# Layer 0 cross attention: the negated row maxima are put into the score banks by ScalarE, and three products accumulate onto them

## The chip, the cores and the metric

The kernel runs on one core of a Trainium2 chip. The metric is the device time of one execution in microseconds (us). A core has five engines that run at the same time, each through its own list of instructions in order, and that wait for one another on semaphores: TensorE (PE in the profile, with its weight loads as PEld), VectorE (DVE), ScalarE (ACT), GpSimd (POOL) and SyncE (SP). TensorE writes its products into PSUM, which has eight banks of 512 four-byte columns for each of 128 partitions; VectorE and ScalarE can read and write PSUM too.

## The reference, cut to what matters

The program computes four layers, each of an attention, a cross attention and a feed-forward part. The change lies in the cross attention of layer 0 alone:

```
q  = ln_lat @ Wq                                  # 2 x 1024 rows
kv = concatenate([xn, ln_lat], axis=1) @ Wkv      # 77 context rows and 1024 rows per batch
k, v = split(kv, 2, axis=-1)                      # 16 heads of 64
weight = einsum('bhld,bhnd->bhln', q * scale, k * scale)
weight = where(full_mask, weight, neg)
weight = softmax(weight.astype(float32), axis=-1)
out = einsum('bhln,bhnd->bhld', weight, v)
```

The softmax is exp(score - maximum of its row) divided by the sum of these, so each query's maximum over the 1101 keys is wanted before its exponentials are made.

## The kernel before, in words

The stage is the function `stage_l0_xattn`. It works on 16 pairs of heads, one after another (8 for each of the 2 batch items; `u` counts them), and for each pair on two halves of 512 queries (`q`, two to a pair). The two heads of a pair lie in the lower and the upper 64 partitions, so that two matmuls of 64 rows, one for each head, run beside each other; in the profile they are one row "x2".

The scores are made transposed: keys on partitions, 512 queries on columns. For each query half there are nine **slots** `n`: eight tiles of 128 keys and one of the 77 context keys. The function `scores(n)` fills two PSUM banks (one for each head; slots alternate between banks 0, 1 and 2, 3) with four products for each head: the high part of k times the high part of q, low times high, high times low (L897), and a fourth (L894) of a matrix of ones with `mrows`, a tile in which one row for each head holds the negated maxima, so that the maximum is subtracted from every row of the bank. ScalarE's `probabilities(n)` (L1012) takes the exponential of each bank into SBUF and so frees the bank. TensorE's `values(n)` (L907) multiplies it with v into bank 4. GpSimd (L873, L870) adds the exponentials up for the sums.

The maxima come from a second, plainer pass that runs ahead of the slots: `maxima(q, i)` makes, with queries on partitions, the product of the high parts alone in **pieces** of 512 keys (L920), or, for the piece of the context keys, eight small products of 78 columns (L924). VectorE reduces each piece to a column of maxima (L1074; the context piece takes a masked addition, L1078, and a reduction, L1081). When the nine pieces of a query half are in, VectorE writes `nm` (L1091, the function `negated`), TensorE transposes it ("turn", L948), and ScalarE copies it, negated, to `mrows` (L1032).

Order is written out by hand. A **cycle** `m` is two slots, and nine cycles make a head pair; this text calls them cycle 0 to cycle 8. In each cycle TensorE does: the first piece of maxima, slot 2m, slot 2m+1, the second piece of maxima, `values` of the two slots of the cycle before, and then what `others_in` lists for this cycle. These others are the next pair's q and k (L964) in cycles 0, 1 and 6, v (L955) in cycles 3, 4 and 7 (in 3, 4, 7 of every other pair and 3, 7 of the rest), turns in cycles 3 and 7, the sums (L935) in 2 and 6, and the output product y (L943) in 2 and 5. Pairs that have v in cycle 4 are called even here, the rest odd. ScalarE does in each cycle the exponentials of slot 2m and 2m+1, between or after them in cycles 5 and 0 a copy of bank 4 (L1019), and then the copies of the others. VectorE does the reductions of the first piece, then what is late from the cycle before, then those of the second piece, and then the rest.

What is late is the low part of k or q: ScalarE copies the high part out of PSUM (L1040), and VectorE makes the low part from the bank and the high part (L1102). For the last k or q of a cycle VectorE does this in the next cycle, after the first piece's reductions (`late_in`).

Pieces of maxima and all others share the three banks 5, 6 and 7 in turn, in the order in which TensorE fills them. With the last other of a cycle in one of the three banks, the first piece of the next cycle takes the two other banks, and the second piece begins with the bank of that last other. So in cycles 1, 2 and 7, which follow a cycle that ends with a k or q, the second piece of maxima waits until VectorE has made that low part. The pieces run `LEAD` = 11 pieces ahead of the slots.

VectorE also makes the reciprocals of the sums (L1116) into a tile `rec`, and the scaled output `oT` (L1125), a query half's in cycles 7 and 8 or 3 and 4.

Of the kernel before, what the change touches and what calls it, by code (L numbers as in the profile page):

```python
# [601 lines left out]
def stage_l0_xattn(g, ws, wH, ctx_rows, mask_row, mask_col, g1, b1, g2, b2, Wo):  # L602
# [12 lines left out]
    with ExitStack() as ctx:  # L615
# [130 lines left out]
        nm, mrows = sb("nm", [P, TC, P]), sb("mrows", [P, 2, CH], F32R)  # L746
# [4 lines left out]
        oraw, sums, rec, oT = sb("oraw", [P, 2, CH]), sb("sums", [P, CH]), sb("rec", [P, CH]), sb("oT", [P, 2, CH])  # L751
# [6 lines left out]
        CYCLES, VALUE_STEPS, LEAD = Q * NT9 // 2, 5, 11  # L758
# [12 lines left out]
        def maxima_in(m):  # L771
            return PIECES[2 * m + LEAD:2 * m + LEAD + 2]

# [14 lines left out]
        def full_in(m):  # L788

            if m == CYCLES:  # L790
# [7 lines left out]
                    3: [("turn", 2 * u + 1, 0)] + ahead_v,  # L798
# [12 lines left out]
        opened = [("k", 0, i) for i in range(3)] + [("q", 0, 0)]  # L811
# [3 lines left out]
        everything = opened + between + [("turn", 0, 0)] + [o for m in range(CYCLES) for o in others_in(m)] + tail  # L815
# [7 lines left out]
        first = [(f"m{q}_{i}_{a}", 2 * (n % 2) + a) for n, (q, i) in enumerate(early + ahead[:1]) for a in range(HN)]  # L823
        fills = first + fills
        fills += [(misc[o], next(turning)) for o in opened + between]
        for piece in ahead[1:]:
            fills += pair_of(piece)
        fills.append((misc["turn", 0, 0], next(turning)))
        for m in range(CYCLES):
            for piece in maxima_in(m)[:1]:  # L830
                fills += pair_of(piece)
            for piece in maxima_in(m)[1:]:
                fills += pair_of(piece)
            fills += [(misc[o], next(turning)) for o in others_in(m)]
# [19 lines left out]
        spread, rooted = g.ev("ln_variance", 1), g.ev("ln_root", 1)  # L854
        inverted, scaled = g.ev("inverted", Q), g.ev("heads_scaled", Q)
        with nc.Block() as block:
# [19 lines left out]
            def _(pe):  # L876
                SIDE = (slice(0, HD), slice(HD, P))

                def scores(n):
                    q, t = divmod(n, NT9)  # L880
                    u, cc = divmod(q, 2)
                    if t == 0:
                        pe.wait_ge(*bk.read(misc["turn", q, 0], 0))
                        if cc == 0:
                            pe.wait_ge(*bk.read(misc["k", u, 2], 0))
                        pe.wait_ge(*bk.read(misc["q", u, cc], 0))
                    keys, at = slice(t * P, t * P + keys_of(t)), slice(cc * CH, (cc + 1) * CH)
                    for a in range(HN):
                        pe.wait_ge(*bk.free(f"s{n}_{a}", 0))
                    for i, (k, x) in enumerate(((kH, qH), (kL, qH), (kH, qL), (None, None))):  # L890
                        for a in range(HN):
                            out = g.bk(bk.bank[f"s{n}_{a}"])[0:keys_of(t), :]
                            if k is None:
                                pe.matmul(out, ones_r[SIDE[a], 0:keys_of(t)], mrows[SIDE[a], q % 2, :], start=False, stop=True)\  # L894
# [3203 lines left out]
```

## Time and profile before

| what | value |
|---|---|
| time, median of 3 runs | 3140.56 us (3136.22 to 3142.24) |
| the profiled execution's own time | 3142.39 us |
| its span (first to last instruction) | 3140.6 us |
| the cycles of this stage within the span | from about 202 us to about 1122 us |
| TensorE busy over the whole span | 2820.8 us, 90% |
| ScalarE busy over the whole span | 1440.1 us, 46% |

The profile's rows give the start of an instruction or of a merged run of them from the span's start, how long it took, the engine, the line of the kernel and the tiles written and read; a bracket at the end gives how long the engine sat idle before it and what released it. A run "x2" has begun with its first and ends with its last instruction. TensorE's matmuls overlap, so what counts there is the distance from one start to the next.

### The profile page before, as it was taken

To read this page: it belongs to the slowest core of one execution; us is meant where nothing else is said; L and a number is where in the kernel's file an instruction comes from. 1 tells how busy PE (TensorE), PEld (TensorE's weight loads), DVE (VectorE), ACT (ScalarE), POOL (GpSimd) and SP (SyncE) were. 2 spreads that over 40 slices of the span, in tenths; PEclk is the share of its full clock that TensorE was granted. 3 is DMA by queue.
4 is the path that set the end of the run, shared out by engine and by line. 5 is a ranking of instruction groups with operands and counts; after the bars stand their busy time and mean duration, and the time that the engine had idled before them with its cause. 6 is when DMAs were issued, how large, how long until landed. Compare 5 with 4: busy or idle time off the path is not lost. (4 is left out here: it accounts for less than half of the span.)

```text
span 3140.6 us, 49850 instructions
## 1 busy us (share of the span) xinstructions
PE 2820.8 (90%) x18998; PEld 1986.5 (63%) x18998; DVE 1892.4 (60%) x3088; ACT 1440.1 (46%) x2409; POOL 1207.9 (38%) x1003
## 2 busy tenths in 40 slices
PE   7979999999999979999998695999687888799877
PEld 6755555555555558888884564999565566444455
DVE  5656666666666653224228775565547758777675
ACT  4334444444444443324324373767432644455664
POOL 0047667667667730000005341566134312222232
PEclk9989999999999989999999896999899899899989
DMA  3000000000000012112100005777300000000010
GB/s 101 17 1 1 1 1 1 1 1 1 1 1 1 1 30 61 48 31 64 47 19 22 23 1 177 213 195 196 107 1 3 18 11 1 2 2 1 1 35 27
DMA packets 108693, 115.09 MB, mean 37 GB/s; under 512 B 13875, under 2 KB 93773, under 8 KB 108461
## 3 DMA queue, kind: packets, MB, share of 16 engines
q1 hardware_dynamic: 94733, 98.18, 10.0%
q0 software_dynamic: 7488, 9.48, 1.6%
q10 hardware_dynamic: 6240, 4.26, 0.4%
q8 instruction: 155, 2.54, 0.3%
q14 instruction: 77, 0.63, 0.1%
HBM read 101.34 MB, written 11.47 MB: 36 GB/s over the span
## 5 line engine op out<-in xcount | busy, mean ns | idle before, releaser
L873 POOL TENSOR_TENSOR ws<-ws 128x512 f32<-128x512 f32 (+1 forms) x448 | 566.1, 1295 | 232.4 <-ACT ws L1012 231.9
L1074 DVE TENSOR_REDUCE mxa<-ps 128x1 f32<-128x512 f32 x512 | 327.0, 684 | 178.9 <-PE ps L920 178.8
L1012 ACT ACTIVATE ws<-ps 128x512 f32<-128x512 f32 x512 | 267.6, 601 | 202.2 <-PE ps L894 185.3
L907 PE MATMUL ps<-ws,v 128*64 128x512 f32 (+1 forms) x1152 | 281.5, 605 | 0.7 <-ACT oraw L1019 0.7
L1288 POOL TENSOR_TENSOR x<-x,ys 128x256 f32<-128x256 f32 x16 | 11.8, 738 | 507.2 <-DVE ys L1499 507.2
L3857 ACT ACTIVATE pT<-ps 128x1024 f32<-128x1024 f32 (+1 forms) x192 | 150.0, 812 | 104.7 <-PE ps L3772 104.5
L3870 DVE TENSOR_REDUCE mx<-ps 128x2 f32<-128x1024 f32 (+1 forms) x192 | 175.3, 952 | 35.7 <-PE ps L3758 30.2
L1943 POOL TENSOR_TENSOR e<-e,sm 128x1232 f32<-128x1232 f32 x48 | 107.9, 2248 | 174.0 <-DVE sm L2213 174.0
L2673 DVE TENSOR_TENSOR w_lo<-w2a,w_hi 128x2048 fp32r<-128x2048 f32 x39 | 89.4, 2292 | 101.1 <-ACT w_hi L2560 101.1
L2472 PE MATMUL ps<-xT,w1r 128*128 128x128 f32 x1248 | 148.1, 278 | 0.0
L920 PE MATMUL ps<-kH,qH 64*128 64x512 f32 x512 | 137.5, 466 | 10.8 <-DVE qL L1102 4.5
L2472 PEld LDWEIGHTS ps<-xT,w1r 128*128 128x128 f32 x1248 | 144.9, 195 | 0.0
L907 PEld LDWEIGHTS ps<-ws,v 128*64 128x64 f32 (+1 forms) x1152 | 69.9, 136 | 116.3 <-issue 80.9
L897 PE MATMUL ps<-qH,kH 64*128 64x512 f32 (+1 forms) x576 | 127.8, 399 | 0.0
L2127 ACT ACTIVATE pT<-ps 77x512 f32<-77x512 f32 x192 | 103.1, 586 | 52.6 <-PE ps L2009 52.4
L894 PE MATMUL ps<-mrows,ones_r 64*128 64x512 f32 (+1 forms) x576 | 126.6, 395 | 0.0
L897 PE MATMUL ps<-qH,kL 64*128 64x512 f32 (+1 forms) x576 | 125.8, 393 | 0.0
L897 PE MATMUL ps<-qL,kH 64*128 64x512 f32 (+1 forms) x576 | 125.6, 392 | 0.0
L3733 POOL TENSOR_SCALAR_AFFINE_SELECT pT<-pT 128x256 f32<-128x256 f32 x128 | 52.0, 407 | 190.6 <-ACT pT L3857 189.3
L920 PEld LDWEIGHTS ps<-kH,qH 64*128 64x128 f32 x512 | 59.0, 184 | 102.4 <-issue 63.5
L2009 PE MATMUL ps<-ident,e 128*77 128x128 f32 x768 | 105.5, 280 | 15.9 <-ACT pT L2127 14.3
L1116 DVE RECIPROCAL rec<-sums 128x128 f32<-128x128 f32 x128 | 112.1, 919 | 6.1 <-ACT sums L1030 5.6
(543 smaller groups left out, 7301.3 us busy)
## 6 DMA issues: line engine op xcount, KB each, us to landing
w1r<-in_f_w SPq DMA_DIRECT2D x39, 1024.0 KB, 5.3
w_raw<-in_c_h SPq DMA_DIRECT2D x32, 512.0 KB, 3.7
w2a<-in_f_w SPq DMA_DIRECT2D x8, 1024.0 KB, 13.1
w_raw<-in_c_w SPq DMA_DIRECT2D x32, 128.0 KB, 2.2
x<-in_x SPq DMA_DIRECT2D x1, 2048.0 KB, 8.5
moe_rows<-rowbuf ACTq DMA_DIRECT2D x4, 512.0 KB, 8.4
moe_acc<-x ACTq DMA_DIRECT2D x1, 2048.0 KB, 9.4
x<-moe_acc SPq DMA_DIRECT2D x4, 512.0 KB, 5.5
```

The lines of the kernel that those rows point to most:

```text
L873: pool.tensor_tensor(now[0:r, :], now[0:r, :], pf[0:r, n % RING, a, :], ALU.add).then_inc(added.sem, 1)
L894: pe.matmul(out, ones_r[SIDE[a], 0:keys_of(t)], mrows[SIDE[a], q % 2, :], start=False, stop=True)\
L897: pe.matmul(out, k[SIDE[a], u % 2, keys], x[SIDE[a], u % 2, at], start=i == 0, stop=False)
L907: ins = pe.matmul(g.bk(4)[SIDE[a], :], v[0:r, u // 2 % 2, t, u % 2 * P + a * HD:u % 2 * P + (a + 1) * HD], pf[0:r, n % RING, a, :], start= ...
L920: ins = pe.matmul(out, qH[SIDE[a], u % 2, cc * CH + j * P:cc * CH + (j + 1) * P], kH[SIDE[a], u % 2, half * CH:(half + 1) * CH], start=Tru ...
L1012: act.activation(pf[0:r, n % RING, a, :], g.bk(bk.bank[f"s{n}_{a}"])[0:r, :], ACT.Exp, bias=bias)\
L1074: dve.tensor_reduce(mxa[:, q % 2, half, a, j:j + 1], src, AXX, ALU.max).then_inc(bk.release(name), 1)
L1116: ins = dve.reciprocal(rec[:, part * P:(part + 1) * P], sums[:, part * P:(part + 1) * P])
L1943: pool.tensor_tensor(ej, ej, sm2[:, r].rearrange("p h f -> p (h f)").unsqueeze(2).broadcast_to([P, G * G, L2]), ALU.mult)\
L2472: ins = pe.matmul(out[:, f * P:(f + 1) * P], w1r[:, i % W1_RING, k, at:at + P], xT[:, i % 2, k, :], start=k == 0, stop=k == KD - 1)
L3857: act.activation(pT[:, n % 2, 2 * pr:2 * pr + 2, lo:CH], g.ps[:, score_bank(n, pr):score_bank(n, pr) + 2, lo:CH], ACT.Exp, scale=HD ** -0.5)\
L3870: dve.tensor_reduce(mx[:, i, half, 2 * pr:2 * pr + 2], g.ps[:, pair(it, m):pair(it, m) + 2, 0:wd], AXX, ALU.max).then_inc(bk.release(f"m{i ...
```

## The change

ScalarE now copies the negated maxima into the two score banks of a slot before TensorE's products (a **seed**, the new function `seed`, two instructions a slot, L1023 of the changed kernel), and the three remaining products of each head accumulate onto it; the fourth product is gone. A seed needs the maxima in all partitions, so after each turn two new products, called **spread**, of the ones with `mrows` (one for each head, L951) fill two of the banks 5, 6, 7, and ScalarE copies them to a new tile `below` (L1056).

```
 def spread_in(m):
     u, i = divmod(m, NT9)
     x = {3: 2 * u + 1, 8: 2 * u + 2}.get(i)
     return [("spread", x, a) for a in range(HN)] if x is not None and x < Q else []
...
 # TensorE, scores(n)
-for a in range(HN):
-    pe.wait_ge(*bk.free(f"s{n}_{a}", 0))
-for i, (k, x) in enumerate(((kH, qH), (kL, qH), (kH, qL), (None, None))):
+pe.wait_ge(*seeded.at(0, HN * (n + 1)))
+for i, (k, x) in enumerate(((kH, qH), (kL, qH), (kH, qL))):
...
 # ScalarE
+def seed(n):
+    if n >= Q * NT9:
+        return
+    q, t = divmod(n, NT9)
+    r = keys_of(t)
+    for a in range(HN):
+        if t == 0:
+            act.wait_ge(*bk.read(misc["spread", q, a], 0))
+        act.wait_ge(*bk.free(f"s{n}_{a}", 0))
+        act.activation(g.bk(bk.bank[f"s{n}_{a}"])[0:r, :], below[0:r, q % 2, a, :], ACT.Copy).then_inc(seeded.sem, 1)
...
 for m in range(CYCLES):
     u, i = divmod(m, NT9)
+    for o in spread_in(m):
+        other(*o)
     probabilities(2 * m)
+    seed(2 * m + 2)
     if i == 5:
         heads_out(2 * u)
     probabilities(2 * m + 1)
+    seed(2 * m + 3)
```

With it, some work moves. `LEAD` is 12 instead of 11, so every piece of maxima is made one place earlier: the context pieces, which stood second in cycle 3 and first in cycle 8, now stand first in cycle 3 and second in cycle 7. The turn of cycle 3 goes to the end of cycle 2. The spreads stand between the two slots in cycles 3 and 8 on TensorE, and ahead of the exponentials on ScalarE. At the start of the stage `negated(0)` goes behind the pieces that are made ahead, of which there are three instead of two, and after it stand the turn, two spreads and four seeds ahead of the first slot's exponentials. The reciprocals are made in place in `sums` (`rec` is gone), so the copy of the next sums waits for `scaled` instead of `inverted`. Of the first k, the context part stands second instead of third.

ScalarE around the end of a head pair (cycles 7 and 8 of an odd one), before: the v and turn copies (L1036, L1032), the exponentials of the two slots of cycle 8 (L1012, `ws` is where they go; `mcol` is the mask of the context keys), then those of cycle 0.

```order
L1036 ACTIVATE v<-ps 77x256
L1032 ACTIVATE mrows<-ps 128x512
L1012 ACTIVATE ws<-ps 128x512 x2
L1012 ACTIVATE ws<-ps,mcol 77x512 x2
L1012 ACTIVATE ws<-ps 128x512 x4
```

And the same place now:

```order
L1060 ACTIVATE v<-ps 77x256
L1054 ACTIVATE mrows<-ps 128x512
L1056 ACTIVATE below<-ps 128x512 x2
L1034 ACTIVATE ws<-ps 128x512 x2
L1023 ACTIVATE ps<-below 128x512 x2
L1034 ACTIVATE ws<-ps,mcol 77x512 x2
L1023 ACTIVATE ps<-below 128x512 x2
L1034 ACTIVATE ws<-ps 128x512 x2
```

Four exponentials of cycle 8 became ten instructions: two copies of the spreads, and two seeds behind each two exponentials.

TensorE in cycle 8, before: the piece of context maxima (L924), the two slots (the second one of the 77 context keys), the second piece (L920) and `values` (L907).

```order
L924 MATMUL ps<-kH,qH 128x78 x8
L897 MATMUL ps<-qH,kH 128x512 x2
L897 MATMUL ps<-qH,kL 128x512 x2
L897 MATMUL ps<-qL,kH 128x512 x2
L894 MATMUL ps<-mrows,ones_r 128x512 x2
L897 MATMUL ps<-qH,kH 77x512 x2
L897 MATMUL ps<-qH,kL 77x512 x2
L897 MATMUL ps<-qL,kH 77x512 x2
L894 MATMUL ps<-mrows,ones_r 77x512 x2
L920 MATMUL ps<-kH,qH 128x512 x2
L907 MATMUL ps<-ws,v 64x512 x4
```

And now:

```order
L924 MATMUL ps<-kH,qH 128x512 x2
L898 MATMUL ps<-qH,kH 128x512 x2
L898 MATMUL ps<-qH,kL 128x512 x2
L898 MATMUL ps<-qL,kH 128x512 x2
L951 MATMUL ps<-mrows,ones_r 128x512 x2
L898 MATMUL ps<-qH,kH 77x512 x2
L898 MATMUL ps<-qH,kL 77x512 x2
L898 MATMUL ps<-qL,kH 77x512 x2
L924 MATMUL ps<-kH,qH 128x512 x2
L911 MATMUL ps<-ws,v 64x512 x4
```

The two products with `mrows` went out of the slots, one pair of spreads came between them, and the context piece is gone to the cycle before.

VectorE at the start of the stage, before: the masked maxima of the first context pieces (L1078, L1081), with the writing of `nm` (L1091) in the middle.

```order
L1091 TENSOR_REDUCE nm<-mxa 128x2x4
L1078 TENSOR_TENSOR ps<-ps,mrow 128x4x77
L1081 TENSOR_REDUCE mxa<-ps 128x4
L1078 TENSOR_TENSOR ps<-ps,mrow 128x4x77
L1081 TENSOR_REDUCE mxa<-ps 128x4
L1074 TENSOR_REDUCE mxa<-ps 128x1 x6
```

And now:

```order
L1109 TENSOR_TENSOR ps<-ps,mrow 128x4x77
L1112 TENSOR_REDUCE mxa<-ps 128x4
L1109 TENSOR_TENSOR ps<-ps,mrow 128x4x77
L1112 TENSOR_REDUCE mxa<-ps 128x4
L1105 TENSOR_REDUCE mxa<-ps 128x1 x4
L1122 TENSOR_REDUCE nm<-mxa 128x2x4
```

The maxima that the first slot waits for (`nm`) were written ahead of the second context piece; now they are written behind it and two plain pieces.

## Rows read from the trace of the kernel before

**Rows 1.** Stretches: length; busy (count) of PE, PEld, DVE, ACT, POOL; clock, DMA, GB/s.

```profile
500.00:600.00 100.00, 99.21 (x632) 58.57 (x632) 63.00 (x101) 44.73 (x84) 67.79 (x54) 1.00 0.00 1
200.00:206.70 6.70, 5.12 (x23) 4.22 (x21) 3.71 (x7) 3.16 (x5) 0.00 (x0) 0.50 0.01 4
```

**Rows 2.** Groups on TensorE, 250 to 1050 us: busy us, mean ns, idle before, releasers.

```profile
L920 PE MATMUL ps<-kH,qH 64*128 64x512 f32 x434 | 116.5, 464 | 6.9 <-DVE kL L1102 2.9 <-DVE qL L1102 2.6
```

**Rows 3.** The page's group of the fourth product, whole span.

```profile
L894 PE MATMUL ps<-mrows,ones_r 64*128 64x512 f32 (+1 forms) x576 | 126.6, 395 | 0.0
```

**Rows 4.** TensorE in order of time, a cycle 1: first piece to second piece.

```profile
501.58 0.68 PE L920 MATMUL ps<-kH,qH 64*128 64x512 f32 x2
501.92 0.56 PE L897 MATMUL ps<-qH,kH 64*128 64x512 f32 x2
...
503.56 0.56 PE L894 MATMUL ps<-mrows,ones_r 64*128 64x512 f32 x2
504.15 0.50 PE L920 MATMUL ps<-kH,qH 64*128 64x512 f32 x2
```

**Rows 5.** VectorE in order of time, the same cycle 1.

```profile
502.12 1.29 DVE L1074 TENSOR_REDUCE mxa<-ps 128x1 f32<-128x512 f32 x2 [0.41 <-PE ps L920]
503.32 0.68 DVE L1102 SCALAR_TENSOR_TENSOR kL<-ps,kH 128x512 fp32r<-128x512 f32 x1
```

**Rows 6.** TensorE in order of time, a cycle 6, around its second piece.

```profile
535.72 0.39 PE L894 MATMUL ps<-mrows,ones_r 64*128 64x512 f32 x2
535.95 0.39 PE L920 MATMUL ps<-kH,qH 64*128 64x512 f32 x2
```

**Rows 7.** ScalarE in order of time: four exponentials, then two masked ones.

```profile
503.14 2.07 ACT L1012 ACTIVATE ws<-ps 128x512 f32<-128x512 f32 x4 [0.85 <-PE ps L894]
...
524.33 1.26 ACT L1012 ACTIVATE ws<-ps,mcol 77x512 f32<-77x512 f32 x2 [0.85 <-PE ps L894]
```

**Rows 8.** ScalarE in order of time, another stage: copies from SBUF to SBUF.

```profile
1410.05 0.62 ACT L1384 ACTIVATE ga_hi<-gf 128x512 fp32r<-128x512 f32 x1
1410.57 0.62 ACT L1363 ACTIVATE w_hi<-w_raw 128x512 fp32r<-128x512 f32 x1
```

**Rows 9.** ScalarE groups by shape, whole span: exponentials of 1024 and 512 columns.

```profile
L3857 ACT ACTIVATE pT<-ps 128x1024 f32<-128x1024 f32 x96 | 96.4, 1025 | 43.0 <-PE ps L3772 43.0
...
L3857 ACT ACTIVATE pT<-ps 128x512 f32<-128x512 f32 x32 | 18.8, 595 | 19.5 <-PE ps L3772 19.4
```

**Rows 10.** TensorE in order of time, a cycle 0: first piece, second piece, values.

```profile
493.77 0.49 PE L920 MATMUL ps<-kH,qH 64*128 64x512 f32 x2
...
495.96 0.86 PE L920 MATMUL ps<-kH,qH 64*128 64x512 f32 x2
496.75 1.94 PE L907 MATMUL ps<-ws,v 128*64 128x512 f32 x8
```

**Rows 11.** VectorE in order of time, the end of that cycle 8 and cycle 0.

```profile
494.81 0.87 DVE L1125 TENSOR_TENSOR oT<-oraw,rec 128x512 f32<-128x512 f32 x1
```

**Rows 12.** TensorE in order of time, an odd pair's cycle 5: first piece, values.

```profile
527.15 0.50 PE L920 MATMUL ps<-kH,qH 64*128 64x512 f32 x2
...
530.16 1.08 PE L907 MATMUL ps<-ws,v 77*64 77x512 f32 x4
```

**Rows 13.** Groups on TensorE, 250 to 1150 us: the context piece's products.

```profile
L924 PE MATMUL ps<-kH,qH 64*128 64x78 f32 x232 | 21.5, 278 | 0.0
```

**Rows 14.** VectorE in order of time, start of the stage.

```profile
199.27 0.18 DVE L1091 TENSOR_REDUCE nm<-mxa 128x8 f32<-128x24 f32 x1 [0.23 <-DVE mxa L1081]
...
201.18 1.28 DVE L1074 TENSOR_REDUCE mxa<-ps 128x1 f32<-128x512 f32 x2
```

**Rows 15.** TensorE in order of time, start of the stage: transposes, first slot.

```profile
199.60 0.82 PE L948 MATMUL ps<-ident,nm 128*128 128x128 f32 x4 [1.37 <-DVE nm L1091]
...
202.72 1.01 PE L897 MATMUL ps<-qH,kH 64*128 64x512 f32 x2
```

**Rows 16.** ScalarE in order of time, start of the stage: the table load.

```profile
201.08 1.28 ACT L1012 ACT_TABLE_LOAD   x1
```

More of the change, by code:

```diff
@@ L772, in maxima_in, with spread_in @@
             return PIECES[2 * m + LEAD:2 * m + LEAD + 2]
+        def spread_in(m):
+            u, i = divmod(m, NT9)
+            x = {3: 2 * u + 1, 8: 2 * u + 2}.get(i)
+            return [("spread", x, a) for a in range(HN)] if x is not None and x < Q else []
         def narrow_in(m):
@@ L814, in stage_l0_xattn @@
         tail = [("y", Q - 2, 0), ("y", Q - 2, 1), ("sums", Q - 1, 0), ("y", Q - 1, 0), ("y", Q - 1, 1)]
-        everything = opened + between + [("turn", 0, 0)] + [o for m in range(CYCLES) for o in others_in(m)] + tail
+        raised = [("turn", 0, 0), ("spread", 0, 0), ("spread", 0, 1)]
+        everything = opened + between + raised + [o for m in range(CYCLES) for o in spread_in(m) + others_in(m)] + tail
         misc = {o: f"{o[0]}{o[1]}_{o[2]}" for o in everything}
@@ L831, in stage_l0_xattn @@
                 fills += pair_of(piece)
+            fills += [(misc[o], next(turning)) for o in spread_in(m)]
             for piece in maxima_in(m)[1:]:
@@ L944, in other @@
                                                 start=True, stop=True, skip_group_check=True)
+                    elif kind == "spread":
+                        pe.wait_ge(*bk.read(misc["turn", x, 0], 0))
+                        ins = pe.matmul(out, ones_r[SIDE[i], :], mrows[SIDE[i], :], start=True, stop=True)
                     elif kind == "turn":
@@ L977, in _ @@
                     maxima(*p)
-                other("turn", 0, 0)
+                for o in raised:
+                    other(*o)
                 for m in range(CYCLES + 1):
@@ L1046, in _ @@
                     other(*o)
-                other("turn", 0, 0)
+                for o in raised:
+                    other(*o)
+                seed(0)
+                seed(1)
                 for m in range(CYCLES):
                     u, i = divmod(m, NT9)
+                    for o in spread_in(m):
+                        other(*o)
                     probabilities(2 * m)
+                    seed(2 * m + 2)
                     if i == 5:
@@ L1179, in stage_l0_xattn @@
         bk.end()
-        for e in (wo_in, spread, rooted, ones_made, zeroed, nm_made, hi_made, pv, added, masked, step, inverted, scaled):
+        for e in (wo_in, spread, rooted, ones_made, zeroed, nm_made, seeded, hi_made, pv, added, masked, step, inverted, scaled):
             e.end()
```

57 lines of the change are left out of this document (28 added, 29 removed).

## The prediction

> **What bounds the kernel now.** The stretches come first, because the change lies in one stage. Between 500 and 600 us TensorE is busy 99.21 of 100 us at the full clock of 2.4 GHz, ScalarE 44.73 and VectorE 63.00 [rows 1]. Read alone, that says that TensorE is the bound, and that each product taken away is time gained. Busy time of overlapping matmuls hides waits, though, so the groups and the order of time come next. The pieces of maxima are held 6.9 us by VectorE's low parts of k and q [rows 2]. One such place: in a cycle 1 the last pair of products of the second slot starts at 503.56 and the second piece only at 504.15, 0.59 later [rows 4]; in a cycle 6, where nothing of the kind stands in the way, it is 0.23 [rows 6]. The 0.36 are a wait for VectorE: it begins the first piece's two reductions 0.54 after that piece has started (502.12 against 501.58), then makes the low part of k, which ends at 503.32 + 0.68 = 504.00, and 0.15 later the second piece goes [rows 4, 5]. So in cycles 1, 2 and 7 the second piece starts 504.15 - 501.58 = 2.57 after the first, whatever the slots between them take. In cycle 0 the second piece is 0.86 long against 0.49 of the first [rows 10]: its second half waits for a reduction that stands behind VectorE's scaling of the output, which ends at 494.81 + 0.87 = 495.68 [rows 11]. TensorE is the bound in the other cycles alone.
>
> **What the change takes away.** 576 fourth products [rows 3] run as 288 pairs. A pair takes 0.23 of TensorE's time (the step in rows 4 and 6), so 288 x 0.23 = 66 us of work, 0.46 in each cycle.
>
> Where it counts: in cycles 1, 2 and 7 nothing. The chain (piece, two reductions, low part, piece) is left as it is, and the slots only end 0.46 earlier in front of it; the wait there grows from 0.36 to 0.82. In cycle 6 all 0.46 is gained, in cycle 4 too, in cycle 5 of an even pair 0.4.
>
> **What it adds on ScalarE.** 576 seeds and 64 spread copies. Exponentials that follow one another come every (2.07 - 0.60) / 3 = 0.49; a masked one takes 1.26 - 0.68 = 0.58 to its successor [rows 7]. No row shows ScalarE writing PSUM. The nearest rows are those exponentials (PSUM to SBUF, 0.49) and copies from SBUF to SBUF, 1410.57 - 1410.05 = 0.52 [rows 8]; I take 0.50, as a seed shares one side with each. From below it is bounded by the time per column, (1025 - 595) ns = 0.43 for 512 columns [rows 9]; from above by no overlap at all with the instruction before, 0.62 [rows 8], or 0.69 if a masked exponential's length is the measure.
>
> A row of ScalarE reads from SBUF and writes to SBUF in 0.62 [rows 8]. The Trainium skill, "ScalarE: Activation LUTs", section "Step-by-step: what each stage is for", says that ScalarE reaches PSUM faster than SBUF, but that this helps only where TensorE does not need most of PSUM. No row here shows the first; the second is so here, since all eight banks are in use and a seed holds a bank longer. With seeds at 0.43 the sum below would be some 4 us lower, about 3139.
>
> Eight instructions in a cycle are 4.0 us on ScalarE, and they begin when the first slot's products are done, 1.33 after the first piece (503.14 - 501.58 = 1.56, less one pair of 0.23) [rows 4, 7]. The last seed has ended about 5.4 after the first piece and its bank may be filled 0.15 later. TensorE wants that bank for the second slot of the next cycle, which is a cycle later plus 0.34 (first piece to slot, rows 4) plus 0.69 (three pairs). So seeds are hidden in cycles longer than about 4.5. Most last 5.6 to 8; the copies of q, k, v and sums come late in their cycles and find ScalarE free, as before. Two places are short:
>
> *Cycle 8 and the cycle 0 after it.* ScalarE first copies the spreads, and these come after the first slot: TensorE issues the first at 1.24 (0.34 + 0.69, and 0.2 for the first piece's second half, whose bank waits for the copy of v), and the copy starts 0.5 later, at 1.74. Then ten instructions, 2 x 0.48 + 2 x 0.49 + 2 x 0.50 + 2 x 0.58 + 2 x 0.50 = 5.1, 0.1 for the tail of the last, 0.15 to reach TensorE: 7.05. TensorE itself has cycle 8 done at 4.66 (0.46 less for the products, 0.24 less since the context piece left: its eight products are 8 x 21.5 / 232 = 0.74 [rows 13] against 0.50 for a plain piece; 0.25 more for a spread pair, 0.2 for the wait just named), and wants the second slot of cycle 0 at 4.66 + 1.03 = 5.69. It waits 1.36. Behind it, slot 0.69 and piece 0.43: values start 7.05 + 1.12 - 4.66 = 3.51 after the first piece of cycle 0, where it was 496.75 - 493.77 = 2.98 [rows 10]. VectorE's scaling no longer holds this piece, it would have at 3.0. Cycle 8 gains 0.25 and cycle 0 loses 0.53: +0.3 for even pairs, +0.1 for odd ones, whose copy of v is shorter.
>
> *Cycle 4 of odd pairs and cycle 5.* Cycle 4 is 3.9 long now. Its first slot starts in time, but with masked exponentials ScalarE ends at about 5.7, and the second slot of cycle 5 waits 0.8. The values there were held until 530.16 - 527.15 = 3.01 by VectorE already [rows 12], so that the two cycles together still gain 0.1.
>
> **What moves.** The turn goes from cycle 3 to cycle 2 at no price: it is the same four transposes, its maxima are reduced 2.57 + 0.54 + 1.29 = 4.4 after the first piece of cycle 2 [rows 5], and it stands behind values, sums and y there. In cycle 3 the context piece and the spreads are new in front: the piece's second bank waits 0.2 for the addition of y, the second spread 0.1 for a reduction, the spreads cost 0.25, and 0.2 more is lost as ScalarE's late copies hold the second piece's bank; with the 0.46 gained, cycles 2 and 3 come to +0.3. In cycle 7 the context piece now stands behind the fixed 2.57 and takes 0.15 longer to the values: +0.15. Reciprocals in place cost nothing: the next sums come 3 to 6 cycles after the scaling that they now wait for.
>
> **The start.** VectorE wrote the first maxima at 199.27; now two pieces that ended at 201.18 + 1.28 = 202.46 stand ahead, and one more of 1.2: it writes them at 203.7, 4.4 later [rows 14]. In between lie, as before, the transposes (0.82) and a copy of 0.6 [rows 15]; new are a spread and its two copies (0.5 + 1.0) and two seeds (1.0), 2.5 in all, less 1.6 which the first slot waited for a piece of maxima that is ready now. The first slot starts at about 208.0 instead of 202.72, +5.3; the table load of 1.28 [rows 16], which lay in a wait, falls behind the seeds and is covered by the first slot's products. Between 200 and 206.7 the granted clock is 0.50, which is 1.2 GHz [rows 1], so the two removed pairs give 0.9 back: +4.5. Work made ahead here is not lost, but it had been hidden.
>
> **The sum.** For an even and an odd pair: cycles 8 and 0 +0.4; cycle 1 0; 2 and 3 +0.6; 4 and 5 -0.8 - 0.1 = -0.9; 6 -0.9; 7 +0.3. That is -0.5 in two pairs, and -4 in the 15 pairs that prepare a next one. The last pair, without q, k and v, has short cycles in which ScalarE's eight or ten instructions are the bound: +1.5 (cycles 3 to 5 together about 14.5 instead of 14, and 1.0 for cycles 8 and 0). With +4.5 at the start: +2. On the profiled execution's own 3142.39 us that is 3144.4; the median of the runs lies 1.8 under that execution, so 3142.6 there. What a measurement can tell from no change is 0.2%, 6.3 us: **about no change**.
>
> **Rivals.** *(A) TensorE is the bound everywhere.* For it speaks 99.21 of 100 us busy [rows 1]. Then 66 us go, 32 spread pairs of 0.25 come (8), and the start costs 4.5: 3140.6 - 66 + 8 + 4.5 = 3087. Against it speaks the step of 0.59 in front of the second piece, 45 times in the stage, and that a piece, two reductions and a low part last 2.57 without any product of the slots. Chance 0.10. A part of it, with the waits at the second piece half as long as worked out, ends about 3125: 0.07.
>
> *(B) ScalarE takes the bound, slower than before.* If a seed does not overlap its neighbours, because it waits for the release that the exponential two places ahead of it posts, it takes 0.62 to 0.69. In cycle 8 four seeds then hold cycle 0 by 0.5 to 0.8 more, in each of 16 pairs (8 to 12 us), and four hold cycle 5 of 8 odd pairs by as much (4 to 6): 3154 to 3161. It decides from about 0.55 per seed on, where the sum leaves 6.3 us. For it speaks that no row shows this form; against it, that exponentials which wait for a bank each run at 0.49 [rows 7]. Chance 0.32.
>
> *(C) TensorE's longer pauses lower the granted clock.* After the pause at the start it stood at 0.50 for the 6.7 us from 200 [rows 1], which costs 3.3 us; once a pair that is 16 x 3.3 = 53, so 3196. Against it: waits of 0.36 and 0.45 have not lowered it anywhere from 500 to 600 us. A pause of 1.36 no row of this stage shows. Chance 0.05.
>
> **How the numbers follow.** Forecast 0.46 (3134.3 to 3146.8); A and its part 0.17, all faster by over 0.2%; B 0.32 and C 0.05, slower. So faster 0.17, same 0.46, slower 0.37. The range takes the forecast, all of B and the upper end of A's part; A itself and C stay out, 0.15 and some more: 3130 to 3163. The predicted time is the forecast's, 3142.6.
>
> **What would show it.** In cycles 1, 2 and 7 the second piece of maxima still starts 2.57 after the first; cycle 6 is 0.46 shorter. The second slot of cycle 0 starts about 2.4 after the first piece instead of 1.26, with ScalarE's seed as releaser; four seeds and exponentials in a row come at 0.49 to 0.50. The first slot comes at about 208. ScalarE is busy about 80 of 100 us, TensorE's clock at 1.00. I am wrong if the second piece follows the slots at 0.23 in cycles 1, 2 and 7 (then A), if seeds step by 0.55 or more (B), or if the clock falls in the middle of the stage (C).

## The result and the profile after

The changed kernel takes 3147.04 us (median of 12 runs, 3141.24 to 3150.55); the kernel before, run beside it, 3139.43 (12 runs, 3136.22 to 3144.86). The ratio is 1.0021, with a 95% interval of 1.0013 to 1.0028: 6.6 us slower, 4.1 to 8.8. The forecast was 3142.6 and about no change; the time lies in the range of 3130 to 3163, but just past what the prediction called no change (0.2%, up to 3146.8). The profiled execution took 3147.04 us, with a span of 3145.3: 4.65 more than the one of before (3142.39), and it is this difference that the readings below divide up.

The page of the changed kernel: busy time of the engines over the span, and three of its groups (busy us, mean ns of one, idle time before, releasers).

```profile
PE 2779.8 (88%) x18486; PEld 1933.6 (61%) x18486; DVE 1892.2 (60%) x3088; ACT 1757.5 (56%) x3049; POOL 1210.1 (38%) x1003
...
L1023 ACT ACTIVATE ps<-below 128x512 f32<-128x512 f32 (+1 forms) x576 | 325.8, 613 | 0.0
...
L898 PE MATMUL ps<-qH,kH 64*128 64x512 f32 (+1 forms) x576 | 141.4, 416 | 24.2 <-ACT ps L1023 23.4
L924 PE MATMUL ps<-kH,qH 64*128 64x512 f32 x512 | 135.6, 467 | 21.0 <-DVE kL L1133 17.2
```

TensorE lost 41.0 us of busy time and ScalarE gained 317.4 (1440.1 before), and no time came out. The two lines of waits say where it went: the slots now wait for ScalarE's seeds, which they could not before, and the pieces of maxima wait for VectorE's low parts. Over the same 250 to 1050 us as [rows 2], where that last wait was 6.9, it is 16.5, all of it on the low part of k:

```profile
L898 PE MATMUL ps<-qH,kH 64*128 64x512 f32 (+1 forms) x492 | 121.2, 411 | 18.6 <-ACT ps L1023 18.6
...
L924 PE MATMUL ps<-kH,qH 64*128 64x512 f32 x436 | 112.7, 463 | 16.5 <-DVE kL L1133 16.5
```

The stretches of [rows 1], and the one between them (length; busy of PE, PEld, DVE, ACT, POOL; clock):

```profile
200.00:206.70 6.70, 3.85 (x10) 1.82 (x9) 3.43 (x8) 1.02 (x2) 0.00 (x0) 0.50 0.00 1
206.70:230.00 23.30, 20.37 (x108) 12.23 (x108) 11.24 (x20) 18.88 (x37) 12.48 (x10) 0.90 0.00 1
500.00:600.00 100.00, 95.35 (x584) 53.46 (x582) 64.53 (x104) 78.91 (x154) 68.75 (x56) 1.00 0.00 1
```

TensorE is busy 95.35 of 100 us instead of 99.21: it does less in the same time. Its clock stays at 1.00. ScalarE is at 78.91, where about 80 was expected. At the start the clock stays at its lower level longer: in the stretch from 206.7, where before it was 1.00, the mean is 0.90.

A cycle 1 in order of time, TensorE and then VectorE, as [rows 4, 5]:

```profile
505.62 0.68 PE L924 MATMUL ps<-kH,qH 64*128 64x512 f32 x2
...
507.13 0.56 PE L898 MATMUL ps<-qL,kH 64*128 64x512 f32 x2
508.18 0.50 PE L924 MATMUL ps<-kH,qH 64*128 64x512 f32 x2 [0.50 <-DVE kL L1133]
```

```profile
506.15 1.29 DVE L1105 TENSOR_REDUCE mxa<-ps 128x1 f32<-128x512 f32 x2 [0.41 <-PE ps L924]
507.36 0.68 DVE L1133 SCALAR_TENSOR_TENSOR kL<-ps,kH 128x512 fp32r<-128x512 f32 x1
```

The second piece starts 508.18 - 505.62 = 2.56 after the first, with six pairs of products between them where there were eight. The step from the last pair to it is 1.05 instead of 0.59. VectorE's chain is the same 1.29 and 0.68, and sets the cycle.

The end of a head pair, TensorE in cycle 0 and ScalarE in cycle 8 before it:

```profile
497.33 0.51 PE L924 MATMUL ps<-kH,qH 64*128 64x512 f32 x2
...
499.67 0.50 PE L898 MATMUL ps<-qH,kH 64*128 64x512 f32 x2 [1.11 <-ACT ps L1023]
```

```profile
494.38 1.09 ACT L1056 ACTIVATE below<-ps 128x512 f32<-128x512 f32 x2 [0.84 <-PE ps L951]
495.36 1.09 ACT L1034 ACTIVATE ws<-ps 128x512 f32<-128x512 f32 x2
496.31 1.15 ACT L1023 ACTIVATE ps<-below 128x512 f32<-128x512 f32 x2
497.35 1.26 ACT L1034 ACTIVATE ws<-ps,mcol 77x512 f32<-77x512 f32 x2
498.49 1.13 ACT L1023 ACTIVATE ps<-below 128x512 f32<-128x512 f32 x2
```

The second slot of cycle 0 starts 2.34 after the first piece and has waited 1.11 for a seed. ScalarE's rows join without a gap from 494.38 to 499.62: here ScalarE is the bound. It starts at 494.38 because it waits for TensorE's spreads, which stand behind the first slot. In a cycle 3 (TensorE, then VectorE) the second spread has a wait of its own: it starts only when VectorE has reduced the context piece in its bank (521.97 + 0.48 = 522.45):

```profile
521.25 0.48 PE L898 MATMUL ps<-qH,kH 64*128 64x512 f32 x1
...
522.51 0.49 PE L951 MATMUL ps<-mrows,ones_r 64*128 64x512 f32 x1
522.51 0.72 PE L898 MATMUL ps<-qH,kH 64*128 64x512 f32 x2
```

```profile
521.97 0.48 DVE L1112 TENSOR_REDUCE mxa<-ps 128x4 f32<-128x308 f32 x1
```

From slot to slot that is 1.26, where three pairs and a spread pair were put at 0.69 + 0.25.

### Where the 4.65 us lie

A cycle's length is the distance from its first slot's first product to that of the next cycle. The sums below are over an even and an odd pair, from the means over pairs 2 to 13.

| cycles | predicted | measured |
|---|---|---|
| 8 and 0 | +0.4 | +0.42 |
| 1 | 0 | 0.00 |
| 2 and 3 | +0.6 | +1.16 |
| 4 and 5 | -0.9 | -1.33 |
| 6 | -0.9 | -0.96 |
| 7 | +0.3 | +0.06 |
| two pairs | -0.5 | -0.65 (116.97 after, 117.63 before) |

The rest is read from the first slot's first product of the pairs (pair 0 first, pair 15 last) and the last slot's:

| stretch | before | after | difference |
|---|---|---|---|
| span's start to the first slot | 202.72 | 208.51 | +5.79 |
| pair 0 | 56.07 | 55.14 | -0.93 |
| pairs 1 to 13 | 763.47 | 759.68 | -3.79 |
| pair 14 | 55.59 | 56.87 | +1.28 |
| pair 15, to its last slot | 40.14 | 41.87 | +1.73 |

These make +4.08 at the last slot; the 0.6 that is left lies behind it.

### The profile page after: what moved, and what is told of

The parts are those of the page before. It is cut to its first block and busy times, and to the rows that moved or that the text cites. A ratio compares the mean times of both kernels' runs of the same rounds, so it can differ in the third digit from the quotient of the medians.

```text
span 3145.3 us, 49275 instructions
## 1 busy us (share of the span) xinstructions
PE 2779.8 (88%) x18486; PEld 1933.6 (61%) x18486; DVE 1892.2 (60%) x3088; ACT 1757.5 (56%) x3049; POOL 1210.1 (38%) x1003
## 5 line engine op out<-in xcount | busy, mean ns | idle before, releaser
L1023 ACT ACTIVATE ps<-below 128x512 f32<-128x512 f32 (+1 forms) x576 | 325.8, 613 | 0.0
L1034 ACT ACTIVATE ws<-ps 128x512 f32<-128x512 f32 x512 | 277.9, 602 | 50.6 <-PE ps L898 41.0
L898 PE MATMUL ps<-qH,kH 64*128 64x512 f32 (+1 forms) x576 | 141.4, 416 | 24.2 <-ACT ps L1023 23.4
L924 PE MATMUL ps<-kH,qH 64*128 64x512 f32 x512 | 135.6, 467 | 21.0 <-DVE kL L1133 17.2
L898 PE MATMUL ps<-qH,kL 64*128 64x512 f32 (+1 forms) x576 | 133.7, 393 | 0.0
L898 PE MATMUL ps<-qL,kH 64*128 64x512 f32 (+1 forms) x576 | 133.5, 392 | 0.0
L924 PEld LDWEIGHTS ps<-kH,qH 64*128 64x128 f32 x512 | 59.5, 185 | 101.3 <-issue 40.1
L1145 DVE RECIPROCAL sums<-sums 128x128 f32<-128x128 f32 x128 | 111.9, 917 | 5.8 <-ACT sums L1052 5.8
```

What stands on the lines that cost most here:

```text
L898: ins = pe.matmul(g.bk(bk.bank[f"s{n}_{a}"])[0:keys_of(t), :], k[SIDE[a], u % 2, keys], x[SIDE[a], u % 2, at], start=False, stop=i == 2, s ...
L924: ins = pe.matmul(out, qH[SIDE[a], u % 2, cc * CH + j * P:cc * CH + (j + 1) * P], kH[SIDE[a], u % 2, half * CH:(half + 1) * CH], start=Tru ...
L1023: act.activation(g.bk(bk.bank[f"s{n}_{a}"])[0:r, :], below[0:r, q % 2, a, :], ACT.Copy).then_inc(seeded.sem, 1)
L1034: act.activation(pf[0:r, n % RING, a, :], g.bk(bk.bank[f"s{n}_{a}"])[0:r, :], ACT.Exp, bias=bias)\
L1145: ins = dve.reciprocal(sums[:, part * P:(part + 1) * P], sums[:, part * P:(part + 1) * P])
```

## The experiments

All ratios are to the kernel before, measured beside it on the same chip; the us are that ratio on 3140. "Two pairs" is the sum of the table above (117.63 before, 116.97 changed).

### The order at the start

The changed kernel with VectorE's `negated(0)`, and TensorE's turn and spreads, ahead of the three pieces that are made ahead.

```diff
 # VectorE (TensorE: `raised` ahead of `ahead`, in the same way)
-for p in ahead:
-    maxima(*p)
 negated(0)
+for p in ahead:
+    maxima(*p)
```

> The changed kernel with its start put back: VectorE writes the first negated maxima ahead of the three pieces that are made ahead, and TensorE does the turn and the two spreads ahead of those pieces. Theory (the start costs about 4.5 us, because two more steps of VectorE stand ahead of the first maxima): the first slot starts at about 204 instead of 208.5, and the kernel is 4 us faster than the changed one, about +2.5 us on the kernel before. Rival (the late start is made up for within the first head pairs, and the loss lies in the cycles): within 1 us of the changed kernel, +6.6 us.

1.0009 (1.0000 to 1.0018), +2.8 us. The first slot came at 207.33, only 1.2 earlier than in the changed kernel, while two pairs stayed at 116.97. The spreads' copies end at 203.76, and then the seeds stand:

```profile
202.68 1.08 ACT L1056 ACTIVATE below<-ps 128x512 f32<-128x512 f32 x2 [0.94 <-PE ps L951]
205.98 2.33 ACT L1023 ACTIVATE ps<-below 128x512 f32<-128x512 f32 x4 [2.22 <-DVE mxa L1105]
```

They wait for the reductions of the pieces made ahead, whose banks they fill. The order alone is thus not the price, and that +2.8 is close to the +2.5 expected is luck: the first slot did not come at 204. The median is 4.7 lower than the changed kernel's, but the intervals overlap and this kernel's profiled execution took 3147.43; a gain beyond 1.2 isn't shown. So the two pieces' banks were tried next: as before, but with the last two of them in banks 5 to 7, so that the seeds need not wait.

```diff
-for n, (q, i) in enumerate(early + ahead) for a in range(HN)]
+for n, (q, i) in enumerate(early + ahead[:1]) for a in range(HN)]
 ...
 fills += [(misc[o], next(turning)) for o in raised]
+for piece in ahead[1:]:
+    fills += pair_of(piece)
```

> The changed kernel with its start put back further than in the run before: VectorE writes the first negated maxima first, the turn and spreads come ahead of the pieces made ahead, and the last two of these pieces lie in the three shared banks instead of the score banks, so that the first seeds wait for no more than one of them. Theory: the first slot starts at about 205 instead of 208.5, 3.5 us faster than the changed kernel, about +3 us on the kernel before. Rival (the first seeds wait for VectorE's backlog anyway): the first slot at 207 or later, a gain of 1 us.

1.0014 (1.0005 to 1.0023), +4.4 us. The seeds are free from 204.53 on, but the first slot came at 208.12 (all before it ran 0.88 later in this execution than in the one above), where 205 was expected: now the piece in front of it waits for VectorE.

```profile
206.83 1.99 PE L926 MATMUL ps<-kH,qH 64*128 64x512 f32 x3 [1.27 <-DVE mxa L1107]
208.12 1.12 PE L900 MATMUL ps<-qH,kH 64*128 64x512 f32 x2
```

Whichever way the banks are given, the first slot stands behind VectorE's reductions of pieces that the larger `LEAD` asks for.

### VectorE's low part earlier, in either kernel

Late low parts go between the first piece's two reductions instead of behind them, in the changed kernel and in the kernel before.

```diff
-def maxima(q, i):
+def maxima(q, i, heads=range(HN)):
 ...
 for p in pieces[:1]:
-    maxima(*p)
+    maxima(*p, (0,))
 for o in late_in(m - 1):
     other(*o)
+for p in pieces[:1]:
+    maxima(*p, (1,))
```

> The changed kernel, but VectorE makes the late low part of k or q between the two reductions of the first piece of maxima instead of behind both (cycles 1, 2 and 7). Theory (the second piece waits for this low part): it starts 1.98 us after the first piece instead of 2.57, so 45 times 0.59 = 26 us faster than the changed kernel, about -20 us on the kernel before. Rival (the step in front of the second piece is TensorE's own, and products are what bounds it): no change, +6.6 us.

> The same one move of VectorE's late low part in the kernel before. Theory: the second piece is held by the end of the slots then, 2.21 us after the first piece instead of 2.57: 45 times 0.36 = 16 us faster than the kernel before; the changed kernel with this move (-20) beats this one by a few us only. Rival (the step is TensorE's own): no change.

In the changed kernel 0.9936 (0.9922 to 0.9949), -20.1 us; in the kernel before 0.9940 (0.9927 to 0.9954), -18.8. Against the changed kernel the move gives 6.6 + 20.1 = 26.7. A cycle 1 of the changed kernel with the move, TensorE and VectorE:

```profile
503.92 0.51 PE L924 MATMUL ps<-kH,qH 64*128 64x512 f32 x2
...
505.43 0.39 PE L898 MATMUL ps<-qL,kH 64*128 64x512 f32 x2
505.89 0.49 PE L924 MATMUL ps<-kH,qH 64*128 64x512 f32 x2
```

```profile
504.45 0.69 DVE L1105 TENSOR_REDUCE mxa<-ps 128x1 f32<-128x512 f32 x1 [1.16 <-PE ps L924]
505.06 0.68 DVE L1133 SCALAR_TENSOR_TENSOR kL<-ps,kH 128x512 fp32r<-128x512 f32 x1
```

One reduction of 0.6 is out of the chain, and the second piece starts 1.97 after the first instead of 2.56. Over 250 to 1050 us the wait for the low part is gone, in this kernel and in the one with four products:

```profile
L924 PE MATMUL ps<-kH,qH 64*128 64x512 f32 x452 | 116.6, 463 | 1.3 <-DVE mxa L1105 0.2
```

```profile
L920 PE MATMUL ps<-kH,qH 64*128 64x512 f32 x446 | 117.5, 448 | 0.9
```

That VectorE set cycles 1, 2 and 7, in a kernel whose TensorE was busy for 99.21 of 100 us, is thereby shown: nothing of TensorE's work was touched, and 18.8 us went.

### Three products without any seed

The kernel before without the fourth product; the maximum is then not subtracted at all. It is the change's gain without its costs.

```diff
-for i, (k, x) in enumerate(((kH, qH), (kL, qH), (kH, qL), (None, None))):
+for i, (k, x) in enumerate(((kH, qH), (kL, qH), (kH, qL))):
 ...
+    ins = pe.matmul(out, k[SIDE[a], u % 2, keys], x[SIDE[a], u % 2, at], start=i == 0, stop=i == 2)
```

> The kernel before with the fourth product left out and nothing in its place: no maximum is subtracted (the softmax is the same as long as the exponentials stay finite), the turns and copies of the maxima stay. This is the gain of the change without its price. Theory (cycles 1, 2 and 7, cycle 0 and cycle 5 of odd pairs don't feel the product): 9 of 18 cycles gain 0.46 each, 31 us in 15 pairs, with the last pair and the start about -34 us. Rival (TensorE is the bound everywhere): 288 pairs of 0.23, -66 us.

> The kernel before without the fourth product (nothing in its place, so no maximum is subtracted) and with VectorE's late low part between the first piece's two reductions. Theory (both edits of 45 cycles meet in the same wait: without the product the slots end 1.72 after the first piece, the low part now frees the bank at 1.98): 45 times 0.59 = 26 us less than without the move, so about -52 us on the kernel before; the fourth product is then worth -52 + 19 = -33 us, more than the -26 that it was worth with the old order of VectorE. Rival (the two edits are independent): -26 - 19 = -45 us.

0.9919 (0.9905 to 0.9932), -25.4 us: of 66 us of removed work not even half, and short of the -34 expected, as cycle 0, which was to stay as it was, grew by 0.22 in each pair. The waits for VectorE took most of the rest; over 250 to 1050 us, with 6.9 in [rows 2]:

```profile
L918 PE MATMUL ps<-kH,qH 64*128 64x512 f32 x452 | 122.0, 466 | 39.9 <-DVE kL L1100 16.5 <-DVE mxa L1072 14.0 <-DVE qL L1100 9.5
```

The second kernel has the low part's move as well: 0.9836 (0.9823 to 0.9850), -51.5. The move alone gave 18.8, so leaving out the fourth product is worth 32.7 there; the two edits are not independent, as -45 lies outside the interval (-47 to -56). Rival A, in which all 66 come out, falls twice. In the changed kernel the seeds, spreads and the start therefore cost 25.4 + 6.6 = 32 us.

The cycles say where. In two pairs this kernel of three products gains 3.66 and the changed one 0.65. Of the 3.01 between them 0.90 lie in cycles 8 and 0, and 2.06 in cycles 2 and 3 (-0.90 here, +1.16 there), which is 8 x 2.06 = 16 us or half of the price. So the dearest place is not where ScalarE is the bound, but where the turn, the context piece and the spreads stand in TensorE's order and wait for banks. That is read from the times; no run took these waits away.

### The spreads' copies later on ScalarE

The changed kernel, with ScalarE copying the spreads behind the first slot's exponentials in cycles 3 and 8 instead of ahead of them.

```diff
-for o in spread_in(m):
-    other(*o)
 probabilities(2 * m)
+for o in spread_in(m):
+    other(*o)
 seed(2 * m + 2)
```

> The changed kernel, with ScalarE's two spread copies of cycles 3 and 8 behind the first slot's exponentials instead of ahead of them. Theory (ScalarE's chain of ten instructions in cycle 8 holds the second slot of cycle 0, and it begins with a wait for the spreads): the chain begins 0.3 earlier, 16 times 0.3 = 5 us faster than the changed kernel, about +2 us on the kernel before. Rival (the seeds do not hold anything that VectorE does not hold too): no change, +6.6 us.

1.0032 (1.0020 to 1.0044), +10.0 us, and two pairs take 118.05: a miss. Cycle 0 became shorter, 7.57 instead of 8.20, but cycle 8 longer (5.33 instead of 4.54) and cycle 3 as well (6.98 instead of 6.50). The spreads sit in banks that the pieces of maxima need, and these now wait for the copy:

```profile
499.56 0.49 PE L924 MATMUL ps<-kH,qH 64*128 64x512 f32 x1 [0.58 <-ACT below L1056]
```

### Seeds of 8 columns

The changed kernel with every seed cut to 8 of 512 columns and the first product overwriting it; the maximum is then not subtracted. All instructions and waits of the seeds stay, only most of ScalarE's time for them goes.

```diff
-act.activation(g.bk(bk.bank[...])[0:r, :], below[0:r, q % 2, a, :], ACT.Copy)
+act.activation(g.bk(bk.bank[...])[0:r, 0:8], below[0:r, q % 2, a, 0:8], ACT.Copy)
```

> The changed kernel with seeds of 8 columns instead of 512, all their waits and signals kept, and the first product of a slot overwriting the bank (so no maximum is subtracted). This is the price of ScalarE's time in the seeds by itself. Theory (seeds hold cycle 0 of each pair, cycle 5 of odd pairs and the short cycles of the last pair, and nothing else): 16 times 0.45, 8 times 0.2 and 2.5 at the start and in the last pair, 11 us faster than the changed kernel, about -5 us on the kernel before. Rival (the seeds' waits, not their length, cost the time): no change, +6.6 us. Rival (ScalarE is the bound throughout): far more than 11 us.

0.9990 (0.9981 to 0.9999), -3.1 us: 9.7 less than the changed kernel. The slots' wait for the seeds is gone (0.0 over 250 to 1050 us), and it is cycles 8 and 0 that are shorter, by 1.17 in two pairs against the changed kernel, and nothing else in the middle of the stage:

```profile
L924 PE MATMUL ps<-kH,qH 64*128 64x512 f32 x444 | 124.1, 466 | 24.5 <-DVE kL L1133 16.4 <-DVE mxa L1105 8.1
...
L898 PE MATMUL ps<-qH,kH 64*128 64x512 f32 (+1 forms) x500 | 120.5, 401 | 0.0
```

Cycles 4 and 5 keep their -1.34, so it is not the seeds' time that holds them. By the medians ScalarE's time for the seeds is thus 9.7 of the 32 us: seeds that take 182 ns instead of 613 bring the change to -3.1. Within the stage the trace shows more: the last slot comes at 1108.29 instead of 1122.07, 13.8 earlier (3.8 of it in the last pair), and 7.5 are lost again behind it, where VectorE's last scaling but one takes 9.72 us instead of 1.85 and TensorE's output product waits for it (rows in the last section).

### One spread instead of two

The changed kernel with one spread; the seeds of both heads take the first head's maxima. It halves the spreads' cost in cycles 3 and 8.

```diff
-return [("spread", x, a) for a in range(HN)] if x is not None and x < Q else []
+return [("spread", x, 0)] if x is not None and x < Q else []
```

> The changed kernel with one spread instead of two in cycles 3 and 8 and at the start: both heads' seeds take the first head's maxima (for the second head that is another number than its own maximum, which the softmax divides out again as long as nothing overflows). This is half the price of the spreads. Theory (a spread costs TensorE in cycles 3 and 8, and one more instruction in ScalarE's chain in front of cycle 0): cycle 3 shorter by 0.3, cycle 8 by 0.1, cycle 0 by 0.5, and about 1 at the start: 16 times 0.9 and 1, 15 us faster than the changed kernel, about -8 us on the kernel before. Rival (the spreads run beside the slots' products and cost nothing): no change, +6.6 us.

1.0013 (1.0004 to 1.0022), +4.1 us, where a gain was expected: a miss. Cycle 8 is 0.3 shorter and cycle 3 0.09, but cycle 0 grew from 8.20 to 8.66. There VectorE's scaling of the output takes twice as long as in the changed kernel, and the second piece, `values` and all behind them wait for the reductions queued after it:

```profile
497.98 1.54 DVE L1154 TENSOR_TENSOR oT<-oraw,sums 128x512 f32<-128x512 f32 x1
499.44 2.47 DVE L1105 TENSOR_REDUCE mxa<-ps 128x1 f32<-128x512 f32 x4
```

In the changed kernel the same row is:

```profile
498.33 0.78 DVE L1154 TENSOR_TENSOR oT<-oraw,sums 128x512 f32<-128x512 f32 x1
```

### The scaling one cycle later

If the scaling holds cycle 0, it should go behind the first piece's reductions. With the low part's move and this one: the changed kernel, the kernel before, and the kernel of one spread.

```diff
 invert(2 * u - 1, 3)
-scale(2 * u - 1)
 ...
 invert(2 * u, 3)
-scale(2 * u)
 ...
 # behind the first piece's reductions
+if u and i == 5:
+    scale(2 * u - 1)
+if u and i == 0:
+    scale(2 * u - 2)
```

> The changed kernel with two moves on VectorE: the late low part between the first piece's two reductions (as in the earlier run), and the scaled output of a query half made one cycle later, behind the first piece's reductions of cycles 0 and 5. Theory (in the changed kernel cycle 0 is held by the seeds, not by VectorE's scaling, and only cycle 5 of odd pairs gains, 0.4 in 8 pairs): 3 us faster than with the late low part alone, about -23 us on the kernel before. Rival (the scaling still holds cycle 0): 16 times 0.5, -30 us.

> The same two moves on VectorE in the kernel before. Theory (there VectorE's scaling holds the second piece of cycle 0 in every pair by 0.5 and of cycle 5 in odd pairs by 0.4): 1.5 in two pairs, 11 us faster than with the late low part alone, about -30 us on the kernel before, so that the kernel with four products beats the one with seeds when VectorE's order is put right in both. Rival (the scaling is hidden): -19 us, like the run with the late low part alone.

> The changed kernel with one spread instead of two (both heads' seeds take the first head's maxima) and with both moves of VectorE: the late low part between the two reductions, the scaled output behind the first piece's reductions of cycles 0 and 5. With one spread alone cycle 0 gave back what cycles 3 and 8 gained, because VectorE's scaling took 1.54 there instead of 0.78 and held the second piece. Theory (a spread has its price, and only VectorE's scaling hid it): in two pairs cycles 3 and 8 are 0.8 shorter and cycle 0 0.35 shorter than with two spreads and the same moves, 8 us faster, about -32 us on the kernel before. Rival (a spread costs nothing): about -24 us, like the run with two spreads and both moves.

The changed kernel: 0.9921 (0.9907 to 0.9934), -24.8 us. The kernel before: 0.9899 (0.9884 to 0.9914), -31.7. One spread: 0.9894 (0.9877 to 0.9910), -33.3. In the kernel before the scaling's move takes 1.11 from cycles 8 and 0 and 0.47 from 4 and 5 in two pairs; in the changed kernel only 0.02 and 0.17, because ScalarE's seeds hold cycle 0 there, not VectorE: with both moves the slots still wait 19.5 us for seeds over 250 to 1050 us, 18.6 without. With one spread alone VectorE's scaling held cycle 0; with the scaling out of the way the one spread is worth 8.5 (33.3 - 24.8), as expected.

So the kernel before with two of VectorE's steps moved, all four products kept, is 31.7 us faster than it was and beats the changed kernel by 38; and on that footing the change itself loses 6.9 us (31.7 - 24.8). Most of what the change takes from TensorE (25.4 of 66 us come out) was not what bounded the kernel.

## Why the prediction was right, and where it was not

**The bound: right.** The step of 0.59 in front of the second piece was read as a wait of 0.36 for VectorE. The 2.57 stayed (2.56), the step grew to 1.05, and moving VectorE's low part alone gave 18.8 us in the kernel before.

**What is taken away: right.** Cycle 6 gained 0.48 for a predicted 0.46 and cycle 1 nothing. That 66 us of work are worth far less is shown by the kernel of three products, -25.4.

**Seeds: nearly right in size, right at cycle 0 and not at cycle 5 of odd pairs.** Four in a row at the start come every (2.16 - 0.61) / 3 = 0.52, not 0.50, and two in a row as 1.12 to 1.15. That is what two copies from SBUF to SBUF took [rows 8] and longer than the exponentials' 0.49 [rows 7]. The Trainium skill, "ScalarE: Activation LUTs", section "Step-by-step: what each stage is for", has ScalarE reach PSUM faster than SBUF. This trace shows next to none of it for a copy of 128x512, and the measurement decides: one takes 0.61 to PSUM and 0.62 to SBUF, and in a row both come every 0.52. Rival B, which needed 0.55, did not come. Without the seeds' time the change would be at -3.1, but the waits in cycles 2 and 3 cost more still. The terms listed for the second slot of cycle 0 add up to 7.09, not 7.05, a slip of no weight.

**Cycles 2 and 3: mis-sized,** +1.16 in two pairs instead of +0.6. The second spread was taken to wait 0.1 for a reduction; it waits until 522.45, and slot to slot it is 1.26. Cycles 4 and 5 (-1.33 for -0.9) and 7 (+0.06 for +0.3) missed the other way, by 0.67 in all: the odd pair's cycles 4 and 5 gained 0.46, not 0.1. There the second slot of cycle 5 does wait for a seed, 0.68 for the 0.8 predicted (it starts at 533.06 instead of 532.15 + 0.23). But `values` start 3.00 after the first piece, as before (3.01, [rows 12]), which the prediction itself put down to VectorE, and the seed's wait lies under that one; with seeds of 8 columns the cycle is no shorter:

```profile
531.35 0.50 PE L924 MATMUL ps<-kH,qH 64*128 64x512 f32 x2
...
533.06 0.50 PE L898 MATMUL ps<-qH,kH 64*128 64x512 f32 x2 [0.52 <-ACT ps L1023]
...
534.35 1.08 PE L911 MATMUL ps<-ws,v 77*64 77x512 f32 x4
```

The sum of two pairs, -0.65 for -0.5, is near by luck: its misses cancel.

**Pair 14: missed.** The prediction counted 15 pairs alike. Pair 14, the last that prepares a next one, makes no v, so its cycles 3 and 7 are short (5.22 and 5.58, against 6.64 and 6.29 in an odd pair), and the cycles behind them find the other engines still at work: where 4 / 15 = 0.27 was to be gained, 1.28 was lost. Its cycle 4 went from 4.38 to 4.94, as its second slot stands for a seed (4.07 with seeds of 8 columns), and its cycle 8 from 4.48 to 5.03, where the second spread waits for VectorE's reduction (5.01 with seeds of 8 columns, so not ScalarE's):

```profile
1053.30 0.50 PE L898 MATMUL ps<-qH,kH 64*128 64x512 f32 x2 [0.76 <-ACT ps L1023]
...
1076.63 0.50 PE L951 MATMUL ps<-mrows,ones_r 64*128 64x512 f32 x1 [0.36 <-DVE mxa L1105]
```

This is the largest single miss, 1.5 of the 2.65 us between the forecast for the profiled execution (+2) and its +4.65. The start adds 0.6 (first slot and pair 0, +4.86 for 4.5 less 0.27), the last pair 0.2, the rest of the program 0.6, and pairs 1 to 13 take 0.3 back.

**The start: right in time, half right in reason.** The first slot came at 208.51 for 208.0, behind `nm`, turn, spreads and seeds as worked out:

```profile
203.61 1.09 PE L955 MATMUL ps<-ident,nm 128*128 128x128 f32 x4 [1.78 <-DVE nm L1122]
...
208.51 0.80 PE L898 MATMUL ps<-qH,kH 64*128 64x512 f32 x2 [0.80 <-DVE mxa L1105]
```

But putting `nm` first gave back 1.2, not the 4.4 that the prediction put on its place: behind it the first slot's banks, or the piece in front of it, wait for the same reductions. The clock also stayed at its lower level past 206.7 (0.90 from there to 230, before 1.00), after TensorE had been busy 3.85 instead of 5.12 of the 6.7 us ahead; how much of the +5.79 that makes was not tried apart.

**Rival C** did not come: the slots' waits of 1.11 left the clock at 1.00 from 500 to 600 us. The median's +6.6 is more than the profiled execution's +4.65 because the kernel before was profiled in an execution 2.96 above its median of 12 runs (3142.39 against 3139.43), the changed kernel in one at its median; the prediction took the median 1.8 under the profiled execution for both.

## What to carry to other kernels

A product taken from an engine that is busy 99% of the time pays only in the stretches where no other engine's chain releases its next instruction: measure from start to start, and look for the steps that are longer than their neighbours, before counting removed work. Where such a chain is found, the cheapest gain is the order within it, here 18.8 us for one instruction of VectorE moved by one place and 31.7 for two. Work that is moved to an idle engine must fit the shortest cycle, not the mean one: ScalarE had 55 of 100 us free, and became the bound in the cycles around the end of a head pair and in the last two pairs. And the price need not lie at the engine that takes the work over: half of it here stood in cycles 2 and 3.

## What the runs showed of the hardware

VectorE's scaling, a product of two SBUF tiles of 128x512, takes 0.69 us where GpSimd is idle and mostly more where it adds tiles in SBUF: up to 1.85 in the changed kernel. GpSimd's adds around the one of 1.54 above:

```profile
497.71 1.26 POOL L881 TENSOR_TENSOR ws<-ws 77x512 f32<-77x512 f32 x1
...
498.93 1.72 POOL L881 TENSOR_TENSOR ws<-ws 77x512 f32<-77x512 f32 x1
```

and around the one of 0.78 in the changed kernel:

```profile
497.27 1.29 POOL L881 TENSOR_TENSOR ws<-ws 128x512 f32<-128x512 f32 x1
498.52 1.72 POOL L881 TENSOR_TENSOR ws<-ws 77x512 f32<-77x512 f32 x1
```

In both the scaling ends 0.55 after the end of the add beside which it began (497.98 + 1.54 = 499.52 against 498.97; 499.11 against 498.56), and the next add takes 0.45 longer than the others' 1.27. The same 0.55 stands in three more places: the kernel before at 494.81 [rows 11], where the add ends at 495.13 and the scaling at 495.68, and the changed kernel at 1100.77 (1101.50 and 1102.05) and at 1121.51 (1122.81 and 1123.36). So in these places the scaling lets the add finish, ends 0.55 after it, and holds the next add meanwhile; how long it appears depends on where in an add it begins. That is what the kernel of one spread met, 0.27 after an add had begun instead of 1.06. The Trainium skill, "SBUF — State Buffer", section "SBUF: two separate sides", says that a VectorE operation with two SBUF inputs and a GpSimd operation that reads SBUF exclude each other from one pair of ports: whichever starts first has it for the whole instruction, and the other waits. These rows agree with it; no experiment here took GpSimd's adds away, so the cause is read from the times and not tested by itself.

The wait can be for more than one add. With seeds of 8 columns, GpSimd makes fourteen adds without a gap near the end of the stage, and a scaling that begins during the seventh ends only 0.55 after the last one (1100.08 + 17.29 = 1117.37, and 1117.92):

```profile
1100.08 17.29 POOL L881 TENSOR_TENSOR ws<-ws 128x512 f32<-128x512 f32 x14
...
1108.20 9.72 DVE L1154 TENSOR_TENSOR oT<-oraw,sums 128x512 f32<-128x512 f32 x1
```

In the kernels of three products the same scaling took 6.27 and, with the low part's move, 8.76. Why it gets in behind one add in most places and not in these is not shown.
